# Another order for the beta product, the first keys and the residual's base in a decoder layer

**Profiler page.** One profiled execution on the slowest core, in us unless ns is written; L12 is line 12 of the kernel. 1 busy time (PEld: TensorE's weight loads), 2 busy tenths in 40 slices (PEclk: granted clock), 3 DMA queues, 4 the chain that ended last, 5 costly groups with the idle time before them and its releaser, 6 DMA issues.

```text
span 63.3 us, 1304 instructions; the slowest of 8 cores (62.2 to 63.3 us)
## 1 busy us (share of the span) xinstructions
PE 58.7 (93%) x393; PEld 48.0 (76%) x393; DVE 45.2 (71%) x173; ACT 34.9 (55%) x106; POOL 26.5 (42%) x54
## 2 busy tenths in 40 slices
PE   4999999999969999999999997999999999999940
PEld 1334798785567978866579947999999999999930
DVE  4363893297999893788665555699999994958960
ACT  5200369998209999416996803298234848574200
POOL 6234400005936777489406670000000999985000
PEclk9999999999999999999999999999999999999999
DMA  0978589999999980000000000000000000000002
GB/s 0 180 109 336 128 149 250 276 279 309 259 288 329 346 307 31 0 0 0 5 0 0 0 0 10 0 0 0 0 0 0 0 0 16 0 0 0 0 0 83
DMA packets 2023, 5.84 MB, mean 92 GB/s; under 512 B 224, under 2 KB 608, under 8 KB 2016
## 3 DMA queue, kind: packets, MB, share of 16 engines
q1 hardware_dynamic: 2016, 5.76, 32.6%
HBM read 5.63 MB, written 0.13 MB: 91 GB/s over the span
## 4 chain that ended last, share of the span: by engine, by line
PE 85%; DVE 7%; issue 2%; POOL 1%; ACT 0%; DVEq 0%
PE ps L1130 13%; PE ps L893 12%; PE ps L962 6%; PE ps L1120 6%; PE ps L1119 6%; PE ps L1118 6%; PE ps L1087 5%; PE ps L1071 3%; PE ps L1079 3%; PE ps L1057 3%; PE ps L926 2%; PE ps L913 2%; PE ps L1045 1%; PE ps L1010 1%; POOL grs L363 1%
## 5 line engine op out<-in xcount | busy, mean ns | idle before, releaser
L356 POOL TENSOR_TENSOR wl<-wffn,wh 128x256 fp32r<-128x256 f32 x15 | 10.6, 742 | 14.0 <-DVE r_tw L818 11.0
L1130 PE MATMUL ps<-wffn,aa 128*128 128x128 f32 x72 | 10.5, 276 | 0.0
L513 ACT ACTIVATE sg<-ps 128x256 f32<-128x256 f32 x16 | 5.9, 384 | 7.1 <-PE ps L1120 7.0
L1118 PE MATMUL ps<-xfh,wh 128*128 128x256 f32 x30 | 9.6, 319 | 0.0
L1130 PEld LDWEIGHTS ps<-wffn,aa 128*128 128x128 f32 x72 | 9.3, 192 | 0.2 <-DVE aa L839 0.2
L893 PE MATMUL ps<-junk 128*128 128x512 bf16 x22 | 8.0, 529 | 0.9 <-DVE junk L547 0.9
L1120 PE MATMUL ps<-xfh,wl 128*128 128x256 f32 x30 | 8.5, 285 | 0.0
L1119 PE MATMUL ps<-xfl,wh 128*128 128x256 f32 x30 | 8.5, 283 | 0.0
L839 DVE TENSOR_TENSOR aa<-sg,ps 128x256 f32<-128x256 f32 (+1 forms) x17 | 6.7, 399 | 1.4 <-PE ps L1130 0.7
L856 DVE SCALAR_TENSOR_TENSOR xtok<-ps,r_tw,xtok 128x128 f32<-128x128 f32 x20 | 6.1, 345 | 0.8 <-PE ps L1130 0.8
L893 PEld LDWEIGHTS ps<-junk 128*128 128x128 bf16 x22 | 2.7, 127 | 4.6 <-issue 3.0
(11 more groups left out here) (194 smaller groups left out, 123.7 us busy)
## 6 DMA issues: line engine op xcount, KB each, us to landing
wffn<-in_wffn SPq DMA_DIRECT2D x6, 576.0 KB, 11.4
early<-in_early SPq DMA_DIRECT2D x1, 408.0 KB, 4.9
proj<-in_proj SPq DMA_DIRECT2D x1, 384.0 KB, 5.4
post<-in_post SPq DMA_DIRECT2D x1, 352.0 KB, 5.6
gproj<-in_gproj SPq DMA_DIRECT2D x1, 280.0 KB, 4.4
ctxT<-in_ctxT SPq DMA_DIRECT2D x1, 256.0 KB, 5.9
xmix<-in_x_mix SPq DMA_DIRECT2D x1, 192.0 KB, 2.7
ints<-in_ints SPq DMA_DIRECT2D x1, 168.0 KB, 2.3
```

The source lines that it names most:

```text
L356: g.tensor_tensor(wl[:, e - WHOLE], wffn[:, e, 0:2 * C], wh[:, e - WHOLE].bitcast(F32), ALU.subtract).then_inc(wl_done, 1)
L513: a.activation(sg[:, e % DEPTH, :], gate, ACT.Silu).then_inc(sg_done, 1)
L1118: t.matmul(dst, hi, xfh[:], start=True, stop=False)
L1130: last = t.matmul(y_at(e, h), aa[:, e % DEPTH, tile(h)], wffn[:, e, 2 * C:3 * C], start=e <= E, stop=e != E)
```

**Timings so far.**

| | us |
|---|---|
| median of 3 runs (65.14 to 65.35) | 65.23 |
| the profiled execution's own time | 65.1 |
| its span, slowest core | 63.3 |
| PE busy | 58.7 (93%) |
| DVE busy | 45.2 (71%) |
| ACT busy | 34.9 (55%) |
| POOL busy | 26.5 (42%) |

**Computes.**

```
y = wkv6(r, k, v, w, u)                       # 256 tokens x 128 channels, 2 heads
yn = (yh - mean) / sqrt(var + 1e-05 * N)      # per head
yn = yn * gamma + beta
x1 = x + (yn * g) @ Wo.T
...
q = layernorm(x1) @ wq.T;  k = ctx @ wk.T     # ctx: 512 x 128
attn = softmax(q @ k.T * SCALE)
```

**Modification.** The beta product moves from behind the second transpose of y to behind the first. The first half of the keys moves from between the transposes to between the output products of the two tiles. VectorE computes base ahead of the second tile's gating, and no longer behind it.

```diff
-            for k in range(NK):
-                head_moments(k)
-                gate(k)
+            head_moments(0)
+            gate(0)
+            head_moments(1)
             dve.wait_ge(ob_pe, 1)
             v.tensor_tensor(base[:], xnat, bank[7][:, 0:S].rearrange("p (k c) -> p k c", k=NK), ALU.add).then_inc(base_done, 1)
+            gate(1)
             dve.wait_ge(base_done, 1)
             for k in range(NK):
                 residual(k)
...
             yT(0)
-            keys(0).then_inc(kk_pe, 1)
-            yT(1)
             pe.wait_ge(g_done, 1)
             pe.wait_ge(wo_scaled, 2)
             for k in range(NK):
                 last = t.matmul(bank[7][:, tile(k)], gg[:, tile(k)], WoTb[:], start=True, stop=True)
             last.then_inc(ob_pe, 1)
+            yT(1)
             for k in range(NK):
                 pe.wait_ge(z_done, k + 1)
                 for n in range(NH):
                     last = t.matmul(bank[OT[k][n]][:, 0:C], z[head(n), tile(k)], WoTg[head(n)], start=True, stop=True)
                 last.then_inc(wo_pe, 1)
+                if k == 0:
+                    keys(0).then_inc(kk_pe, 1)
             pe.wait_ge(kk_done, 1)
             keys(1).then_inc(kk_pe, 1)
```

**Outcome.** Slower: a run takes 0.59% more time than it did.

The changed kernel takes 65.66 us (median of 23 runs) where the kernel before took 65.26 us (23 runs beside it): ratio 1.0059, 95% interval 1.0042 to 1.0076, slower by 0.39 us (0.0059 of 65.26). The ratio leaves out one run of the changed kernel, of 72.1 us, in which the cores of one die had a lower granted clock. The table takes one stretch from every core's trace: from the start of ScalarE's first copy of y to the first scores product. Ahead of it nothing was changed.

The account below looks back on a forecast made before the run. The keys' chain through both evictions to the x1T copy and scores was taken to bound the kernel: +0.35, less about 0.1 for overlap and slack, +0.25 us on 65.23, so 65.48 us, range 65.15 to 65.70.

Parts of the forecast that it names:

- The keys would be evicted later, from near 27.85: TensorE to ScalarE: first keys, behind four output products, end near 27.85 instead of starting near 26.08; eviction ends at 28.25.
- The sum, +0.25 us: Whole kernel: keys chain +0.35, ScalarE overlap and slack ahead of the scores about -0.1, giving +0.25 us on 65.23.
- the keys' chain, +0.35 less 0.1: TensorE and ScalarE before the scores: second keys' eviction ends at 29.35 instead of 28.97; counted as +0.35 us.
- Overlap on ScalarE and slack: ScalarE and the slack ahead of the scores: takes about 0.1 us off the keys chain's delay.
- x1, what VectorE's residual steps give, some 0.25 us sooner: VectorE: base starts near 27.0, the second gating fills only the gap before the first residual; x1 comes some 0.25 us earlier.
- VectorE's gain lies off the path: VectorE: the 0.25 us won there lies off the path from keys to scores and softmax, whose delay is kept.
- The wait of the second keys for the first eviction: TensorE: the first keys' eviction ends at 28.25; second keys then run 28.3 to 28.95 instead of ending at 28.55.
- The gaps around the 64-row products: TensorE: only durations entered, eight 64-row products 0.72 us and keys behind 0.70; four products put first keys near 27.15.
- The strongest way to no loss: TensorE: products and keys interleave more tightly, keys end by 27.55, x1T copy keeps 29.00; 65.2 us, or 65.0; no chance given.

**Why the prediction was right.**

The forecast was slower, 65.48 us in a range of 65.15 to 65.70; measured were 65.66 us, ratio 1.0059 (1.0042 to 1.0076), near the top of the range. Times with a plus are counted from the start of ScalarE's first copy of y. The main cause is the place of the first keys (the first half of KK) on TensorE. Between the two groups of output products their eviction comes 1.2 us later, where it had 0.71 us of slack ahead of the second keys. The second keys start 0.49 us later; the last they waited for was that eviction, but TensorE's own sequence in this order would have brought them 0.37 us later without it. The second eviction and the x1T copy stand behind them on ScalarE, and the scores start 0.33 us later. With the first keys of the changed kernel put back to the nearest earlier place, ahead of both groups of output products, the stretch from the first y copy to the scores fell from 4.51 us to 4.20 (4.18 before) and the time to 65.42 us (1.0012, 0.999 to 1.0034). With their move made alone in the kernel before, the stretch was 4.97 us and the time 66.13 us (1.0119).

Point by point:

- **The keys would be evicted later, from near 27.85.** From the y copy's start this is +2.58; measured +2.64. The second keys were put at +3.03 and came at +3.07. The order of keys, eviction, keys, eviction, copy was read right; its last eviction was mis-timed (next point).
- **The sum, +0.25 us.** The mechanism was right and the size low: the scores lost 0.33 us, and the time 0.39 us. The term was the keys' chain, +0.35 less 0.1. The first eviction came 0.06 us and the second 0.13 us later than forecast (+3.81, not +3.68), so that the second had lost 0.49 us. Most of the 0.13 is a slip in the sum: it let the second keys run 0.65 us (28.3 to 28.95) and the eviction start then, where in the kernel before the eviction started 0.74 us behind the keys' start (27.85 to 28.59). Overlap on ScalarE and slack gave back 0.16 us (0.49 less 0.33), and not 0.1. The slack was there because the keys' chain was not the last to arrive in the kernel before: its recorded chain came to the scores through the first tile's x1, ready at 28.58, and its transpose (28.64 to 28.97).
- **x1, what VectorE's residual steps give, some 0.25 us sooner.** This step failed for the second tile. The first tile's x1 ended at 28.58 before and at 28.41 after, 0.38 us sooner from the y copy (+3.31, +2.93). The second ended at 29.22 and 29.35, only 0.08 us sooner (+3.95, +3.87), as its output products stood behind the first keys and VectorE waited 0.21 us for them. The forecast had followed VectorE's queue and not what TensorE's new order did to VectorE's inputs.
- **VectorE's gain lies off the path.** Right for the changed kernel: with VectorE's old order put back alone the stretch stayed at 4.51 us (65.66 us, 1.0046, 1.0024 to 1.0068). It was the changed order of the keys that put it there; in the kernel before the recorded chain ran through x1. No run tried an earlier x1 with the keys left where they were.
- **The wait of the second keys for the first eviction.** It is a link of the chain but not most of the price: with a bank of their own, and so no wait, the second keys started 0.12 us sooner, the stretch was 4.36 us and the time 65.52 us (1.0031, 1.0003 to 1.006). What is left, 0.18 us, is TensorE's sequence itself, in which the second keys still came 0.37 us later than before.
- **The gaps around the 64-row products.** They were in the forecast only through their durations, 0.72 us for eight of them and 0.70 us for the keys behind. Two groups need 0.42 us each to the next product where one group of eight took 0.65 us (27.20 to 27.85): 0.19 us more. With the output products over all 128 rows in both orders of the work (each then sums both heads, which is not the layer), the orders were 0.21 us apart (4.40 and 4.19 us) and not 0.33. So the pair puts 0.12 us on this split; it is no clean price, as a group over 128 rows is itself 0.09 us longer (0.51 and 0.42 us to the next product). The 0.18 us left without the wait and the 0.21 us left without the split are not two shares of one sum: no run took away both.
- **The strongest way to no loss** needed the first keys through by 27.55, +2.28. They ended at 28.08, +2.60.

**What to carry to other kernels.**

When an instruction moves down an in-order queue, ask two things: what its consumer's slack was (here 0.71 us, and the move was 1.2), and which instructions of other chains it now stands in front of. Putting other work into a gap is not free if the work that stood there fed a long chain of evictions: the keys' move out of the gap cost 0.79 us of the stretch, and the beta product in their place gave 0.46 back. Where two chains meet, look up which came last before the change: here it was the other one, and that took 0.16 us off the loss. Compare traces over a stretch that begins behind everything unchanged: here it repeated to 0.02 us over eight cores, while starts differed by more than 1 us between cores and the narrowest interval of a ratio was 0.0034 wide, for an effect of 0.0059.

**What the runs showed of the hardware.**

Weights for the half array waited until the full-array product ahead was nearly through. In the changed kernel with VectorE's old order the second z was ready at 27.54, the keys' product was recorded from 27.47 to 28.17, and the weights of the second output products loaded at 28.10, after 0.33 us without a load and with nothing named that they waited for. In the changed kernel with output products over 128 rows the same load started 0.06 us behind its z (27.59, 27.65), while the keys' product was recorded to 27.81. The first keys took 0.70 us behind a 64-row group, where their weights loaded as the product began (27.38), and 0.60 behind a full-array one, where the weights loaded 0.11 us ahead (27.10, 27.21). A load that is not ahead is enough for the 0.70: the second keys took it behind 128 rows too, as they had waited for the eviction (28.28 for both). The Trainium skill, "TensorEngine Tiling (Array Packing)", section "Key Properties", says that changing the tiling mode drains TensorE; the late loads at each change fit that, and one more group of 64 rows went with 0.12 us of the stretch.

Eight instructions (four products) over 128 rows in place of 64 cost next to nothing in the order of before: the stretch was 4.19 us and 4.18. The 64-row ones are closer together (eight take 0.65 us to the next product, against 0.90 us over 128 rows, 27.23 to 28.13 on that run's clock). But they start 0.09 us later (+1.93, +1.84) and the keys behind them take 0.10 us longer, so that the second eviction starts only 0.05 us sooner (+3.32, +3.37), and the keys' chain had that much slack.

The timeline of the changed kernel named a wrong releaser: z for the second output products, which had been ready for 0.25 us (27.76 to 28.01) when the weights loaded. Only the run with z 0.31 us earlier, and no earlier load, settled that.
